# Reordering the second attention's pipeline on four engines and merging its two norms

### What is the reference?

```python
def _layernorm(x, eps=1e-05):
    m, v = mean(x), var(x)
    return (x - m) / sqrt(v + eps)

def attn1(inputs):                      # inputs = _layernorm(h)
    xn = (inputs - mean) / sqrt(var + 1e-05) * ln_gamma + ln_beta
    xh = xn.reshape(b, s, H, Dh)        # H = 8, Dh = 32
    q, k, v = xh @ Wq + bq, xh @ Wk + bk, xh @ Wv + bv
    p = pe.reshape(s, H, Dh) @ Wp
    content = einsum('bqhd,bkhd->bhqk', q + u_bias, k)
    pos = _rel_shift(einsum('bqhd,khd->bhqk', q + v_bias, p))
    attn = softmax((content + pos) / sqrt(e))
    return einsum('bhqk,bkhd->bqhd', attn, v).reshape(b, s, e) @ Wo + bo

def ffn1(x):                            # x = _layernorm(h)
    x_int = clip(round(x / scale), -127, 127)
    return (x_int * scale) @ (ternary_weight - 1) + bias

h = h + attn1(_layernorm(h))
h = h + ffn1(_layernorm(h))
```

### Which lines change?

The two norms become one. After the first norm with variance v the mean is 0 and the variance is v / (v + e), so the two together are (x - m) / sqrt(v (1 + e) + e²) with e = 1e-5. The statistics are taken once, GpSimd multiplies by 1 + 1e-5 and adds 1e-10 before the power, and the buffer `x`, its statistics and one normalise go away. The sixteen exponentials are cut in two halves with a signal each; ACT evacuates the probabilities, the projections, `yt` and the position scores ahead of them, and `ot` between the halves. DVE and PE get new orders. The sync engine issues the store of the result after the shifted loads and no longer before them.

```diff
--- before.py
+++ after.py
@@ -1536,11 +1536,12 @@
     scale, scale_c, scale_i = sb("scale", [P, 1]), sb("scale_c", [P, 1]), sb("scale_i", [P, 1])
     ident16 = shared["ident16"]
     carrier = sb("carrier", [P, 1])
+    twice = sb("twice", [P, 2, 2])
 
     st = sb("st", [P, 3, 2, 6])
     mv = sb("mv", [P, 3, 2, 2])
     rtmp, rs = sb("rtmp", [P, 3, 2]), sb("rs", [P, 3, 2])
-    x, xn = sb("x", [P, W]), sb("xn", [P, W])
+    xn = sb("xn", [P, W])
     xnt = sb("xnt", [P, 2, DC, 2 * TOK])
     qu, kt = sb("qu", [P, 2, DC, 2 * TOK]), sb("kt", [P, 2, DC, 2 * TOK])
     qv = sb("qv", [P, DC, 2 * TOK])
@@ -1598,10 +1599,6 @@
             if live(1):
                 sp.wait_ge(pos_evac, 4 * s1 + 4)
                 sp.dma_start(scratch[o].rearrange("i q k -> q i k"), posb[:]).then_inc(pos_out[o], 16)
-            if live(4):
-                sp.wait_ge(res_done, s4 + 1)
-                sp.dma_start(out[bass.ds(2 * s4, 2)].rearrange("s t d -> t s d"),
-                             res[:, half].rearrange("p (s d) -> p s d", s=2)).then_inc(out_sem[half], 16)
             if live(1):
 
                 sp.wait_ge(pos_out[o], 16 * (j1 + 1))
@@ -1610,6 +1607,10 @@
                 dst = shifted[:, o].rearrange("p (i k) -> p i k", k=TOK)
                 for q in range(2):
                     sp.dma_start(dst[:, q * HH:(q + 1) * HH], src[:, q * HH:(q + 1) * HH]).then_inc(shift_in[o], 16)
+            if live(4):
+                sp.wait_ge(res_done, s4 + 1)
+                sp.dma_start(out[bass.ds(2 * s4, 2)].rearrange("s t d -> t s d"),
+                             res[:, half].rearrange("p (s d) -> p s d", s=2)).then_inc(out_sem[half], 16)
         pipeline(sp, PAIRS, 4, body)
         for i in range(2):
             sp.wait_ge(out_sem[i], 16 * PAIRS // 2)
@@ -1622,13 +1623,20 @@
             pool.wait_ge(s, n)
         g.memset(ones[:], 1.0)
         g.memset(posb[:, :, 0:1], 0.0)
+        g.memset(twice[:, 0], 1.0 + 1e-5)
+        g.memset(twice[:, 1], 1e-10)
         g.memset(wbd[:], 0.0).then_inc(s_z, 1)
-        lks = [Links(pool, shared["pool_chain"][n], 1, PAIRS) for n in range(3)]
+        lks = [Links(pool, shared["pool_chain"][n], 2 - n // 2, PAIRS) for n in (0, 1, 2)]
 
         def rsqrt(n, s):
             pool.wait_ge(stat[n], s + 1)
             wait(pool, rsr[n], s)
-            lks[n].at(s)(g.tensor_tensor(out=rtmp[:, n], in0=mv[:, n, :, 1], in1=eps5[:, 0:2], op=ALU.add))
+            if n == 0:
+                lk = lks[0].at(s)
+                lk(g.tensor_tensor(out=rtmp[:, 0], in0=mv[:, 0, :, 1], in1=twice[:, 0], op=ALU.mult))
+                lk(g.tensor_tensor(out=rtmp[:, 0], in0=rtmp[:, 0], in1=twice[:, 1], op=ALU.add))
+            else:
+                lks[n].at(s)(g.tensor_tensor(out=rtmp[:, n], in0=mv[:, n, :, 1], in1=eps5[:, 0:2], op=ALU.add))
             g.tensor_tensor(out=rs[:, n], in0=rtmp[:, n], in1=neghalf[:, 0:2], op=ALU.pow).then_inc(rsr[n], 1)
 
         def gather(s, slot):
@@ -1647,7 +1655,6 @@
             if live(0):
                 gather(it + 1, 1 - half)
                 rsqrt(0, it)
-                rsqrt(1, it)
             if live(3):
                 s3 = it - 3
                 rsqrt(2, s3)
@@ -1723,8 +1730,8 @@
 
         def p_transposes(s, k):
 
-            if k == 0:
-                pe.wait_ge(exp_done, s + 1)
+            if k % 2 == 0:
+                pe.wait_ge(exp_done, 2 * s + k // 2 + 1)
             if k < 2:
 
                 wait(pe, (pt_evac_a, pt_evac_d)[k], 2 * s)
@@ -1784,23 +1791,25 @@
 
         def body(it, j, half, live):
             s1, s2, s3, s4, o = it - 1, it - 2, it - 3, it - 4, 1 - half
-            if live(1): x_transposes(s1)
             if live(3):
                 p_transposes(s3, 0)
                 p_transposes(s3, 1)
-            if live(1): project(s1, o, 0, q_filled, [(xt_evac, 2 * s1 + 2)])
+            if live(1): x_transposes(s1)
             if live(3):
                 p_transposes(s3, 2)
                 p_transposes(s3, 3)
-            if live(2): content_scores(s2, half, 0)
-            if live(1): project(s1, o, 1, k_filled, [(q_evac, 4 * s1 + 4)])
-            if live(2): content_scores(s2, half, 1)
+            if live(2):
+                content_scores(s2, half, 0)
+                content_scores(s2, half, 1)
+            if live(1): project(s1, o, 0, q_filled, [(xt_evac, 2 * s1 + 2)])
             if live(3): values(s3, o)
-            if live(2): v_proj(s2, half)
-            if live(1): position_scores(s1, o)
             if live(4): y_transposes(s4)
+            if live(1):
+                position_scores(s1, o)
+                project(s1, o, 1, k_filled, [(q_evac, 4 * s1 + 4)])
             if live(3): o_transposes(s3)
             if live(4): ffn(s4)
+            if live(2): v_proj(s2, half)
             if live(3): out_proj(s3)
         pipeline(pe, PAIRS, 4, body, peel=6)
 
@@ -1854,29 +1863,31 @@
             wait(act, f_done, s)
             a.activation(yt[:].rearrange("p a b -> p (a b)"), bank[4][:].bitcast(BF16)[:, 0:W], ACT.Copy).then_inc(yt_evac, 1)
 
-        def exps(s, half):
-            act.wait_ge(nb_ready, s + 1)
-            wait(act, on_done, s - 1)
-            wait(act, pt_filled, 4 * s)
-            for i in range(H2):
+        def exps(s, half, part):
+            if part == 0:
+                act.wait_ge(nb_ready, s + 1)
+                wait(act, on_done, s - 1)
+            wait(act, pt_filled, 4 * (s - 1) + 2 * part + 2)
+            for i in range(part * HH, (part + 1) * HH):
                 ins = a.activation(probs[:, i * TOK:(i + 1) * TOK], sc[:, i * TOK:(i + 1) * TOK], ACT.Exp,
                                    bias=nbias[:, i:i + 1], scale=HSCALE, accum_out=psums[:, half, i:i + 1])
             ins.then_inc(exp_done, 1)
 
         def body(it, j, half, live):
             s1, s2, s3, s4, o = it - 1, it - 2, it - 3, it - 4, 1 - half
+            if live(3): pt_copy(s3, 0)
             if live(1): xt_copy(s1, o)
-            if live(3): pt_copy(s3, 0)
+            if live(3): pt_copy(s3, 2)
             if live(1): q_copy(s1, o)
-            if live(3): pt_copy(s3, 2)
-            if live(2): exps(s2, half)
+            if live(4): yt_copy(s4)
             if live(1):
 
                 pos_copy.other, pos_copy.count = half, j
                 for r in range(RT):
                     pos_copy(s1, r)
-            if live(4): yt_copy(s4)
+            if live(2): exps(s2, half, 0)
             if live(3): ot_copy(s3)
+            if live(2): exps(s2, half, 1)
         pipeline(act, PAIRS, 4, body, peel=6)
 
     @block.vector
@@ -1900,7 +1911,7 @@
         dve.wait_ge(s_pre, 4)
 
         chain = shared["dve_chain"]
-        lf, lh, lt = Links(dve, chain[0], 6, PAIRS), Links(dve, chain[1], 2, PAIRS), Links(dve, chain[2], 4, PAIRS)
+        lf, lh, lt = Links(dve, chain[0], 1, PAIRS), Links(dve, chain[1], 2, PAIRS), Links(dve, chain[2], 4, PAIRS)
         ls, lo, lc = Links(dve, chain[3], 1, PAIRS), Links(dve, chain[4], 1, PAIRS), Links(dve, chain[5], 2, PAIRS)
 
         def pair(s):
@@ -1945,24 +1956,16 @@
             ins.then_inc(added, 1)
             dve.wait_ge(added, s + 1)
 
-        def front_a(s):
+        def front_stats(s):
             lf.at(s)
             wait(dve, xn_ready, s)
-            lf(v.memset(carrier[:], 0.0))
-            lf(v.memset(carrier[:], 0.0))
             v.memset(carrier[:], 0.0)
             stats(lf, pair(s), 0)
 
-        def front_b(s):
+        def front_apply(s):
             dve.wait_ge(rsr[0], s + 1)
-            lf(normalise(x, pair(s), 0))
-            stats(lf, x, 1)
-
-        def front_c(s):
-            dve.wait_ge(rsr[1], s + 1)
             wait(dve, xt_filled, s)
-            lf(v.memset(carrier[:], 0.0))
-            normalise(xn, x, 1).then_inc(xn_ready, 1)
+            normalise(xn, pair(s), 0).then_inc(xn_ready, 1)
 
         def pt_copy(s, k):
             dve.wait_ge(pt_filled, 4 * s + k + 1)
@@ -1986,7 +1989,7 @@
                 dve.wait_ge(c_filled, 4 * s + r + 1)
                 if r == 0:
                     dve.wait_ge(shift_in[half], 32 * j)
-                    wait(dve, exp_done, s)
+                    wait(dve, exp_done, 2 * s)
                 view = lambda b: b.rearrange("p (a r k) -> p a r k", r=RT, k=TOK)[:, :, r]
                 v.tensor_tensor(view(sc[:]), bank[r][:].rearrange("p (a k) -> p a k", k=TOK), view(shifted[:, half]),
                                 ALU.add).then_inc(s_added, 1)
@@ -2031,19 +2034,19 @@
 
         def body(it, j, half, live):
             s1, s2, s3, s4, o = it - 1, it - 2, it - 3, it - 4, 1 - half
-            if live(3): pt_copy(s3, 1)
+            if live(3):
+                pt_copy(s3, 1)
+                pt_copy(s3, 3)
+            if live(4): quantise(s4)
+            if live(2): add_scores(s2, half, j)
             if live(0):
                 positions(it + 1, j + half, 1 - half)
                 combine(it, j, half)
-            if live(3): pt_copy(s3, 3)
```

(7 more changed lines are left out.)

### Where does the old version spend its time?

How to read it: one execution, slowest core, us unless ns; L and a number is a source line. 1 busy time by engine, 2 the same in 40 slices (tenths; PEclk the granted TensorE clock), 3 DMA queues, 4 the chain that set the end, 5 groups by cost and what they waited for, 6 DMA issues and landing times. The chain is left out here.

```text
span 4122.1 us, 70706 instructions
## 1 busy us (share of the span) xinstructions
PE 3480.5 (84%) x19484; PEld 2358.1 (57%) x19549; DVE 2647.5 (64%) x7190; ACT 1821.5 (44%) x5749; POOL 1250.2 (30%) x1903
## 2 busy tenths in 40 slices
PE   5999999999999999998798989699975676676676
PEld 2666666666666666665576666366643455455454
DVE  4777777777777777774576766433334566566564
ACT  2555555555555555554343343133323443444443
POOL 3434343434343434341132323200003232232230
PEclk9999999999999999998799999799985666676676
DMA  1000000000000000000100000122224443443442
GB/s 56 3 2 3 2 2 3 2 3 2 3 2 3 2 3 2 3 1 23 66 30 22 31 26 33 61 86 88 87 69 91 93 99 90 95 100 86 97 98 55
DMA packets 208166, 166.80 MB, mean 40 GB/s; under 512 B 16059, under 2 KB 198098, under 8 KB 207570
## 3 DMA queue, kind: packets, MB, share of 16 engines
q1 hardware_dynamic: 195218, 130.73, 12.9%
q0 software_dynamic: 12864, 35.14, 2.8%
HBM read 86.92 MB, written 78.91 MB: 40 GB/s over the span
## 5 line engine op out<-in xcount | busy, mean ns | idle before, releaser
L315 PE MATMUL bank<-wqkv,xt 128*128 128x512 f32 x1536 | 746.6, 609 | 28.2 <-DVE t L597 27.7
L459 ACT ACTIVATE probs<-bank,nbias,qscale 128x128 f32<-128x128 f32 x1024 | 456.9, 471 | 173.6 <-DVE nbias L619 173.6
L262 POOL TENSOR_TENSOR rsh<-rtmp,neghalf 128x8 f32<-128x8 f32 x256 | 419.2, 1638 | 20.1
L315 PEld LDWEIGHTS bank<-wqkv,xt 128*128 128x128 f32 x1536 | 263.0, 191 | 235.0 <-issue 186.6
L617 DVE TENSOR_REDUCE smax<-bank 128x4 f32<-128x512 f32 x256 | 176.3, 689 | 288.3 <-PE bank L343 275.0
L1862 ACT ACTIVATE c_probs<-c_sc,c_nbias 128x128 f32<-128x128 f32 x512 | 197.4, 387 | 322.6 <-DVE c_nbias L1995 322.6
L261 POOL TENSOR_TENSOR rtmp<-ssq,eps 128x8 f32<-128x8 f32 x256 | 73.6, 288 | 794.8 <-DVE ssq L590 768.8
L366 PE MATMUL bank<-vbuf,probs_t 128*128 128x64 f32 x2048 | 258.9, 280 | 2.3
L366 PEld LDWEIGHTS bank<-vbuf,probs_t 128*128 128x128 f32 x2048 | 241.5, 194 | 24.8 <-DVE obuf L628 16.5
L1406 PE MATMUL bank<-b_w,b_nx 128*128 x544 | 246.6, 596 | 0.0
L395 PE MATMUL bank<-wo,ot 128*128 128x256 f32 x1024 | 236.1, 384 | 0.3 <-ACT ot L477 0.2
(11 more groups left out here) (309 smaller groups left out, 7456.7 us busy)
## 6 DMA issues: line engine op xcount, KB each, us to landing
scratch<-c_posb SPq DMA_DIRECT2D x32, 1032.0 KB, 8.4
c_shifted<-scratch SPq DMA_DIRECT2D x64, 512.0 KB, 4.8
b_x<-sorted_x SPq DMA_DIRECT2D x136, 128.0 KB, 2.1
sorted_y<-b_nx SPq DMA_DIRECT2D x136, 128.0 KB, 1.7
out<-c_res SPq DMA_DIRECT2D x32, 256.0 KB, 6.1
idm<-in_idm SPq DMA_DIRECT2D x64, 64.0 KB, 2.5
b_w<-in_l_ew SPq DMA_DIRECT2D x1, 4096.0 KB, 13.7
wqkv<-in_wqkv_t SPq DMA_DIRECT2D x1, 3072.0 KB
```

The costliest lines, as they stand in the source:

```text
L262: g.tensor_tensor(out=rsh[:, c], in0=rtmp[:, 0:8], in1=neghalf[:, 0:8], op=ALU.pow).then_inc(rs_ready, 1)
L315: ins = t.matmul(bank[c % 2][:], xt[:, half, d], wqkv[:, d, c * BANK:(c + 1) * BANK], start=(d == 0), stop=(d == DC - 1))
L459: ins = a.activation(probs[:, g % 2, j], bank[4 + g % 2][:, j * TOK:(j + 1) * TOK], ACT.Exp, bias=nbias[:, g % 2, j:j + 1], scale=qscale[: ...
```

### How long did it take before?

| | before |
|---|---|
| time, median of 3 runs | 4141.68 us (4135.97 to 4148.5) |
| span of the profiled execution | 4122.1 us |
| PE busy, whole span | 3480.5 us (84%) |
| DVE busy | 2647.5 us (64%) |
| ACT busy | 1821.5 us (44%) |
| last stage, 3082 to 4122 us: PE / DVE / ACT busy | 704.02 / 606.29 / 407.19 us of 1040 |
| granted clock of PE in the last stage | 0.68 |

### Did it help?

Run time went down by 5.5%.

The changed kernel takes 3914.32 us (median of 4 runs, 3911.18 to 3917.57) against 4139.31 us for the kernel before (4 runs; the first 3 of them gave 4141.68); the ratio is 0.9452, with a 95% interval of 0.9436 to 0.9467. It is 225 us faster.

The account below looks back on a forecast made before the run. A loop through all engines, none full, sets the last stage's pace. DVE's and PE's legs give 22.5 to 27.5 us a pair, taken as 25.3 against 30.0; 31 steps save 146, less fill 140: 4002 us, range 3925 to 4075.

Parts of the forecast that it names:

- a loop through all engines: Last stage: no engine is the limit; PE, DVE and ACT wait on one another in a loop, 30.0 us a pair.
- the exponentials would leave it: ACT in the last stage: `yt` and the position copy go ahead of the exponentials, and out_proj is taken off them.
- two legs: What stays in the loop: DVE about 16.5 us, then PE 6.0 to 11 us; a pair takes 22.5 to 27.5 us.
- PE's leg: PE from the transposes of the output to the end of `out_proj`: 6.0 us at the high clock, 11 at the low.
- the two prices: PE's time from the output's transposes to the end of `out_proj`: 6.0 us at the high clock, 11 at the low.
- DVE's leg: DVE from the residual to `o_norm`: about 16.5 us a pair with issue gaps.
- a longer fill: Start of the last stage: a longer fill takes a little off the 146 us saved, leaving 140 us.
- fast case: Low end of the estimated time of a pair in the last stage: 22.5 us, against 25.3 us taken.
- the removed norm: DVE loses one set of statistics (0.75 us) and one normalise (0.73 us), with small links about 1.9 us a pair.
- The strongest rival: DVE's early `add_scores` waits for the shifted scores' memory round trip; pair 31 us, kernel 4170 us; chance of slower 0.04.

### Why the saving was larger than predicted

**The main cause: a shorter chain through the engines.** In the kernel before, a pair of sequences took 30.05 us, although PE had 21 us and DVE 19 us of work in it: maximum on DVE, sixteen exponentials on ACT (6.3 us), position and `yt` copies, `ffn`, `out_proj` and the next pair's transposes followed one another. In the changed kernel a pair takes 23.66 us, and 31 steps of 6.4 us are 198 of the 212 us by which the last stage is shorter in the two profiled executions; the other 14 us are a shorter fill. With the exponentials put back ahead of the copies in the changed kernel, it took 4022.92 us instead of 3914.32: about half of the gain hangs on their place. With ACT's new order alone on the kernel before, the gain is 1.6%, at an unchanged clock of 0.70. With everything new but the exponentials first, it is 2.7%, mostly from the new orders of DVE and PE; which of the two brings it stays open. The parts sum to 4.3% and the whole is 5.5%: each cut shows fully only when the other waits are gone.

**The mechanism was forecast rightly in the main.** The prediction named a loop through all engines, said that the exponentials would leave it, and left two legs in it: DVE from the residual to `o_norm`, estimated at 16.5 us, and PE from the transposes of the output to the end of `out_proj`, 6 to 11 us. The chain of waits of the changed kernel shows these two legs and no exponential, in the mean of 31 steps with 16.06 and 7.60 us.

**The step that failed was the size of PE's leg, and with it the time of a pair.** The sum put PE's leg at 8.8 us, between 6.0 us at the high clock and 11 us at the low, and so a pair at 25.3 us. Measured it is 7.60 us, and a pair takes 23.66 us. The share of the low clock was guessed nearly right: in one pair it lasts to about 3526 of 3521.8 to 3529.3 us, and the second half of `out_proj` runs at the full clock (four instructions in 1.06 us in the chain). What was too high in the main are the two prices. With needless matmuls that keep the clock up, the leg takes 5.1 us and not 6.0. The same work at the low clock, added up from rows of the kernel before, is about 10 us and not 11. The 6.1 us of `out_proj` that it gave for the low clock are those of the slower of two kinds of pairs in the kernel before; in the other kind it takes 4.6 us. Over 31 steps PE's leg makes 37 us of the miss. DVE's leg, 16.06 us and not 16.5, makes 14 us. The prediction also added 6 us for a longer fill, and the fill was 14 us shorter: another 20 us. The last 13 us are no mechanism: they are the distance of the two profiled executions from the medians. That of the kernel before, from which the steps were read, was some 15 us faster than the median from which the saving was subtracted. These four cover the 225 - 140 = 85 us to within 1 us. The range did not even reach its own fast case: a pair of 22.5 us gives about 3915 us by the same sum, and the low end was 3925 us.

**One term of the sum was no gain of its own.** The prediction counted the removed norm, 1.9 us of DVE work a pair, as work taken out of the loop. The merge was not worth that: with the merge alone the kernel before gained 0.25%, about half of it in the fill, and kept its step of 30.1 us, and with the second norm put back between `o_norm` and the residual the changed kernel took 3917.82 us, a step of 23.67 us. DVE waits for `out_proj` there anyway (2.4 us a pair in the changed kernel). So the norm needs only to be off the leg, by removing it or by moving it behind `o_norm`. What it would cost in the changed kernel ahead of `o_norm`, where its statistics stood before, no run shows.

**The strongest rival, a stall on the shifted scores, did not come.** It was said that `add_scores` might meet the round trip through memory, and the kernel take 4170 us. In the changed kernel DVE waited for the loaded scores four times in the whole stage, 23.0 us in all: 20.9 us of it in the fill, 2.2 us in one of the last pairs, and nothing between. Issuing the store of the result first again changed nothing either (3912.9 us). The rival was not far off, though: with PE kept busy in the gap, the step fell to 22.4 us and the store (9.9 us) and the load (5.5 us) of the scores entered the chain. At that step DVE waited for them 0.9 us in seventeen pairs, so the round trip just fits there and costs next to nothing yet.

**The clock is a minor part of the gain.** It rose from 0.70 to 0.85, which invites the reading that the clock made the kernel faster. But needless matmuls that fit PE's gaps raised it to 0.91 in the kernel before and brought only 1.8% (4062.88 us). The same in the changed kernel (0.95) brought another 0.6% (3880.63 us). Near the full clock on both sides the medians still differ by 182 us of the 225, and a pair by 5.9 us of the 6.4, so eight to nine tenths of the gain are the chain. That the risen clock is mostly a consequence of the shorter gaps is argued: no run sets the gaps and the clock apart without adding matmuls. This split has one caveat: the added matmuls occupy PE. In the changed kernel these needless matmuls hold up the transposes of the output by 0.8 us a pair, so the 0.6% is less than the clock alone is worth there: PE's leg got 2.2 us shorter, of which 1.3 us a pair came through.

The Trainium skill, page "TensorE: Matmul & The Clock Gate", section Part 1 (The HAM clock gate), describes a gate that passes half or all of a 2.4 GHz clock, according to how busy PE has lately been. The traces agree on the two levels: the rows show 0.50 and 1.00, with mixtures only in stretches that hold a change. They agree on the cause in most places: in the changed kernel the clock fell when PE had been idle since about 3517 us and was back in the stretch from 3526 us, after some 4 us of work without a pause. But in the changed kernel with needless matmuls that fit the gap it fell at about 3438 us (0.91 in the stretch before, 0.50 in the one behind) while PE had been busy without a pause since 3432 us, since 3434.6 us with the 128x32 matmuls of `values`. What made it fall there is not shown.

### What carries over to other kernels?

Where no engine is full, write down the chain of one step and ask of every long operation in it whether the next link needs it or only stands behind it in program order; moving short evacuations ahead of the sixteen exponentials was worth more here (1.6% alone) than the norm removed (0.25% alone). Work removed from an engine counts only if it lies on a leg that somebody waits for; moving it to where the engine waits anyway gives the same. Price a low clock by the stretch of the loop that is slow, test it with matmuls that fit the gap, and compute savings from medians and step times of the same executions.

### What did the runs show of the hardware?

- A 128x512 f32 matmul is two instructions in the trace and takes 0.88 us at the full clock (eight in 7.03 us, x16 in the row). That is 0.44 us or about 1055 cycles of 2.4 GHz for each instruction of 512 columns, so about four cycles a column in all. The Trainium skill, page "FP8 and Floating Point Precision", section "TensorE Precision Notes", says that true FP32 takes four passes through the array; the rows agree.
- Needless matmuls in an idle stretch can pay: in the kernel before, seven of them a pair, of 0.88 us each, made it 1.8% faster. With thirteen it was 0.9% slower, as `ffn` and `out_proj` stood behind them.
- How long PE works at the low clock before it is back varies. In the kernel before it came back some 3 us after `ffn` began in one pair (3510.1 us, back between 3512 and 3514 us) and some 11 us after it in another (3601.0 us, back after 3612 us), with PE busy without a pause both times. That is why `out_proj` takes 4.6 us in one pair and 6.2 us in the next.
- The store of the scores to DRAM (1032 KB) took 9.3 us from issue to landing in the changed kernel and 8.4 us in the kernel before, each half of the shifted load (512 KB) 5.3 and 4.8 us.
